# A convolution moved from TensorE to VectorE in a Mamba and mixture-of-experts kernel

### What is the reference?

```python
def mamba_block(x, Wi, bi, cw, cb, Wx, Wdt, bdt, A_log, D, Wo, bo, dt_rank, n):
    d_inner = A_log.shape[0]
    xr = x @ Wi.T + bi
    xs, res = jnp.split(xr, 2, axis=-1)
    xs = depthwise_conv1d(jnp.swapaxes(xs, 1, 2), cw, cb)
    xs = jax.nn.silu(jnp.swapaxes(xs, 1, 2))
    x_dbl = xs @ Wx.T
    dlt, B, C = jnp.split(x_dbl, [dt_rank, dt_rank + n], axis=-1)
    delta = jax.nn.softplus(dlt @ Wdt.T + bdt)
    A = -jnp.exp(A_log)
    y = selective_scan(xs, delta, A, B, C, D)
    y = y * jax.nn.silu(res)
    return y @ Wo.T + bo
```

### What does the change do?

All four convolutions of a stage are made by DVE. Batch 1 gets a plain projection of its first half (2 matmuls in place of 10), a padded row `zz[1]` and five DVE instructions, placed ahead of those of batch 0's first half. ACT's Silu for it now reads that result with one bias, and stands behind both batches' gates. The weights with folded taps, their transposes and the corrected biases for the edge tokens are gone from the part ahead of the stages.

```diff
     def act_layer(l):
-        return (... + both(f"z{l}") + of(0, f"zz{l}", f"conv{l}") + of(1, f"xs{l}")
-                + of(0, f"gate0{l}", f"gate1{l}") + of(1, f"conv{l}", f"gate0{l}", f"gate1{l}") + of(0, f"xs{l}") + ...
+        return (... + both(f"z{l}") + both(f"zz{l}") + of(0, f"conv{l}")
+                + of(0, f"gate0{l}", f"gate1{l}") + of(1, f"conv{l}", f"gate0{l}", f"gate1{l}", f"xs{l}") + of(0, f"xs{l}") + ...
...
-        winT = sb("winT", [P, NL, K + 2 * HF, P])
+        winT = sb("winT", [P, NL, 2 * HF, P])
...
-        WB = K + 2 * HF
+        WB = 2 * HF
...
-                        if x_ == 0:
-                            act.wait_ge(dve_done, at(dve_of, p, f"zztap{K - 1}{l}0"))
-                            act.activation(u[x_][:, 0, :], u[x_][:, 0, :], ACT.Silu, bias=cb_s[:, l, 0:1]).then_inc(act_done, 1)
-                            return
-                        act.wait_ge(pe_done, at(pe_of, p, f"xs{l}{x_}"))
...
+                        act.wait_ge(dve_done, at(dve_of, p, f"zztap{K - 1}{l}{x_}"))
+                        act.activation(u[x_][:, 0, :], u[x_][:, 0, :], ACT.Silu, bias=cb_s[:, l, 0:1]).then_inc(act_done, 1)
...
                     second_half(0)
-                    first_half(1)
                     gates(0)
                     second_half(1)
                     gates(1)
+                    first_half(1)
                     first_half(0)
                     rows_out(1)
...
-                        pe.wait_ge(act_done, at(act_of, p, f"xs{l}0" if x_ == 0 else f"gate0{l}1"))
+                        pe.wait_ge(act_done, at(act_of, p, f"xs{l}{x_}"))
...
-                    project(0, 0, K)
-                    for c in range(NC):
-                        for k in range(K):
-                            off = c * BANK + k
-                            ins = nc.tensor.matmul(ps[:, 4 + c, :], winT[:, l, k, :], xn[1][:, off:off + BANK],
-                                                   start=(k == 0), stop=(k == K - 1))
-                    ins.then_inc(pe_done, 1)
+                    for x_ in pair:
+                        project(x_, 0, 0)
...
-            for l in range(NL):
-                for k in range(K):
-                    nc.vector.tensor_scalar(wi_t[:, l * K + k, :], wi_n[:, l, 0, :], cw_s[:, l, 0, k:k + 1], None,
-                                            ALU.mult).then_inc(tap_scaled, 1)
...
-                    for edge in (zz[:, 0:PAD], zz[:, PAD + L:]):
+                    for edge in (zz[0][:, 0:PAD], zz[0][:, PAD + L:], zz[1][:, 0:PAD], zz[1][:, PAD + L:]):
                         nc.vector.memset(edge, 0.0).then_inc(dve_done, 1)
...
                     for x_ in pair:
                         conv(x_, 1, z[x_], "z", "tap")
-                    conv(0, 0, zz, "zz", "zztap")
+                    for x_ in (1, 0):
+                        conv(x_, 0, zz[x_], "zz", "zztap")
```

More of the change, by code:

```diff
@@ L74, in act_layer @@
     def act_layer(l):
-        return (both(f"sq{l}") + both(f"ln{l}", f"rstd{l}") + both(f"z{l}") + of(0, f"zz{l}", f"conv{l}") + of(1, f"xs{l}")
-                + of(0, f"gate0{l}", f"gate1{l}") + of(1, f"conv{l}", f"gate0{l}", f"gate1{l}") + of(0, f"xs{l}") + of(1, f"xd{l}") + of(0, f"xd{l}")
+        return (both(f"sq{l}") + both(f"ln{l}", f"rstd{l}") + both(f"z{l}") + both(f"zz{l}") + of(0, f"conv{l}")
+                + of(0, f"gate0{l}", f"gate1{l}") + of(1, f"conv{l}", f"gate0{l}", f"gate1{l}", f"xs{l}") + of(0, f"xs{l}") + of(1, f"xd{l}") + of(0, f"xd{l}")
                 + of(1, f"abs0{l}", f"abs1{l}", f"exp0{l}", f"log0{l}") + of(1, f"exp1{l}", f"log1{l}")
@@ L80, in dve_layer @@
     def dve_layer(l):
-        return (both(f"xn{l}") + of(0, f"edge0{l}", f"edge1{l}") + both(*[f"tap{k}{l}" for k in range(K)])
-                + of(0, *[f"zztap{k}{l}" for k in range(K)]) + of(1, f"relu0{l}", f"relu1{l}") + of(0, f"relu0{l}", f"relu1{l}")
+        return (both(f"xn{l}") + both(f"edge0{l}", f"edge1{l}") + both(*[f"tap{k}{l}" for k in range(K)])
+                + of(1, *[f"zztap{k}{l}" for k in range(K)]) + of(0, *[f"zztap{k}{l}" for k in range(K)]) + of(1, f"relu0{l}", f"relu1{l}") + of(0, f"relu0{l}", f"relu1{l}")
                 + of(0, f"delta0{l}", f"du0{l}", f"delta1{l}", f"du1{l}")
@@ L86, in pe_layer @@
     def pe_layer(l):
-        return (both(f"ms{l}") + both(f"z{l}") + of(0, f"zz{l}") + of(1, f"xs{l}") + both(f"res0{l}", f"res1{l}")
+        return (both(f"ms{l}") + both(f"z{l}") + both(f"zz{l}") + both(f"res0{l}", f"res1{l}")
                 + of(1, f"xp{l}") + of(0, f"xp{l}") + of(1, f"dt0{l}", f"dt1{l}") + of(0, f"dt0{l}", f"dt1{l}")
@@ L152, in program @@
         A_s = sb("A_s", [P, NL, HF, N])
-        bw = sb("bw", [P, NL, HF, K])
-        cbias = sb("cbias", [P, 2 * PAD + 1, NL, HF])
         w1_s = sb("w1_s", [P, EX, H])
@@ L194, in program @@
         Cn = work[:, 6 * HF * L:6 * HF * L + DEEP * BANK].rearrange("p (k t) -> p k t", t=BANK)
-        zz = work[:, 4 * HF * L:4 * HF * L + L + 2 * PAD]
+        zz = [work[:, (4 + x) * HF * L:(4 + x) * HF * L + L + 2 * PAD] for x in pair]
         otok, xtok = (tok[:, a:a + 2, :].rearrange("p x (t d) -> p x t d", d=D) for a in (0, 2))
@@ L211, in program @@
         vec_n = flat[0:NV, used:used + P]
-        wi_t = hs[:, :, :].rearrange("p r t -> p (r t)")[:, 0:NL * K * D].rearrange("p (t c) -> p t c", c=D)
         stat = [dBu[:, x, :] for x in pair]
@@ L228, in program @@
         act_const = sem("act_const")
-        tap_scaled = sem("tap_scaled")
         pe_w = sem("pe_w")
@@ L485, in _ @@
                                        bias=bi_s[:, l, 1:2]).then_inc(act_done, 1)
-                    act.wait_ge(pe_done, at(pe_of, p, f"zz{l}0"))
-                    act.activation(zz[:, PAD:PAD + L], banks(0, 2), ACT.Identity, bias=bi_s[:, l, 0:1]).then_inc(act_done, 1)
+                    for x_ in pair:
+                        act.wait_ge(pe_done, at(pe_of, p, f"zz{l}{x_}"))
+                        act.activation(zz[x_][:, PAD:PAD + L], banks(4 * x_, 2), ACT.Identity, bias=bi_s[:, l, 0:1]).then_inc(act_done, 1)
                     def second_half(x_):
@@ L642, in _ @@
                 for blk in range(WB):
[L643 to L647, removed]
+                    src = wi_n[:, l, blk, :]
                     nc.tensor.transpose(ps[:, l * WQ + blk // 4, P * (blk % 4):P * (blk % 4 + 1)], src, ident[:, :]).then_inc(pe_w, 1)
@@ L778, in gates @@
                     def gates(x_):
-                        for f, freed in enumerate(("zz" if x_ == 0 else "xs", "z")):
+                        for f, freed in enumerate(("zz", "z")):
                             pe.wait_ge(act_done, at(act_of, p, f"{freed}{l}{x_}"))
-                            project(x_, 2 * f, K + HF + f)
+                            project(x_, 2 * f, HF + f)
                     def low_rank(x_):
-                        pe.wait_ge(act_done, at(act_of, p, f"xs{l}0" if x_ == 0 else f"gate0{l}1"))
+                        pe.wait_ge(act_done, at(act_of, p, f"xs{l}{x_}"))
                         for c in range(NC):
@@ L804, in _ @@
                         pe.wait_ge(dve_done, at(dve_of, p, f"xn{l}{x_}"))
-                        project(x_, 2, K + 1)
-                    project(0, 0, K)
-                    for c in range(NC):
-                        for k in range(K):
-                            off = c * BANK + k
-                            ins = nc.tensor.matmul(ps[:, 4 + c, :], winT[:, l, k, :], xn[1][:, off:off + BANK],
-                                                   start=(k == 0), stop=(k == K - 1))
-                    ins.then_inc(pe_done, 1)
+                        project(x_, 2, 1)
+                    for x_ in pair:
+                        project(x_, 0, 0)
                     gates(0)
@@ L932, in _ @@
             nc.vector.tensor_copy(iota[:, :, :], iota_i[:, :, :]).then_inc(dve_const, 1)
[L934 to L942, removed]
             for l in range(NL):
@@ L964, in _ @@
             nc.vector.tensor_copy(rwT[:, :], ps[:, 1, 0:E]).then_inc(w_ready, 1)
-            dve.wait_ge(dve_const, 3 + 2 * len(inside) + NL * HF + 1)
+            dve.wait_ge(dve_const, 2 + NL * HF + 1)
             for p in range(0, NB // 2):
```

### What does the profiler show before the change?

The page is one execution under the profiler, slowest core; times in us unless marked ns, Lnnn a source line. Parts: engine busy times, 40 slices in busy tenths (PEclk is TensorE's granted clock), DMA queues, the critical chain, the costliest instruction groups (busy, mean ns, idle before and its releaser), DMA issues.

```text
span 1471.1 us, 16302 instructions
## 1 busy us (share of the span) xinstructions
PE 1324.0 (90%) x5376; PEld 817.8 (56%) x5376; DVE 1129.1 (77%) x1351; ACT 1024.8 (70%) x1784; POOL 909.0 (62%) x574
## 2 busy tenths in 40 slices
PE   5879999978999987999986999999599999789997
PEld 3345655435555536777632565553355555467774
DVE  3589999658999947856554999996599998487563
ACT  3678988467888854555466988875688986555554
POOL 1168888326889845565502888880388888545652
PEclk9989999988999997999998999999799999889998
DMA  5112222012232310000001232320133322000000
GB/s 157 33 50 87 97 90 94 15 33 58 89 96 88 94 36 0 1 1 0 1 29 32 83 90 94 94 72 0 32 86 94 93 87 72 0 1 1 1 1 29
DMA packets 52006, 77.60 MB, mean 53 GB/s; under 512 B 6257, under 2 KB 18514, under 8 KB 51922
## 3 DMA queue, kind: packets, MB, share of 16 engines
q1 hardware_dynamic: 51922, 76.56, 17.4%
HBM read 73.92 MB, written 2.62 MB: 52 GB/s over the span
## 4 chain that ended last, share of the span: by engine, by line
PE 56%; POOL 24%; DVE 8%; ACT 7%; issue 4%; SPq 0%; DMA 0%; POOLq 0%; DVEq 0%; ACTq 0%
POOL hs L429 22%; PE ps L866 19%; PE ps L757 14%; PE ps L709 7%; PE ps L774 3%; PE ps L811 2%; PE ps L789 2%; PE ps L692 2%; PE ps L742 2%; DVE hs L1054 2%; POOL last L425 2%; ACT dBu L464 1%; ACT dBu L466 1%; PE ps L858 1%; PE ps L672 1%
## 5 line engine op out<-in xcount | busy, mean ns | idle before, releaser
L429 POOL TENSOR_TENSOR hs<-hs,work 128x1024 f32<-128x1024 f32 x256 | 607.9, 2376 | 65.4 <-DVE hs L1054 56.6
L757 PE MATMUL ps<-hs,ident 128*128 128x512 f32 x1024 | 491.9, 605 | 15.4 <-POOL hs L429 15.3
L551 ACT ACTIVATE tok<-work,A_s 128x512 f32<-128x512 f32 x512 | 341.6, 714 | 76.5 <-DVE hs L1054 67.4
L540 ACT ACTIVATE dBu<-sp,BT 128x256 f32<-128x256 f32 x768 | 330.9, 494 | 36.0 <-DVE sp L1026 36.0
L709 PEld LDWEIGHTS ps<-ident,dBu 128*128 128x128 f32 x2048 | 239.9, 142 | 143.7 <-issue 115.9
L1054 DVE TENSOR_TENSOR_SCAN hs<-tok,ps 128x512 f32<-128x512 f32 x256 | 298.3, 1207 | 25.6 <-PE ps L709 17.5
L1054 DVE TENSOR_TENSOR_SCAN hs<-tok,last,ps 128x512 f32<-128x512 f32 x256 | 313.4, 1266 | 5.1 <-PE ps L709 4.6
L709 PE MATMUL ps<-ident,dBu 128*128 128x128 f32 x2048 | 268.2, 274 | 12.9 <-ACT dBu L540 11.3
L434 POOL TENSOR_TENSOR glo<-dBu,ghi 128x512 fp32r<-128x512 f32 x144 | 189.3, 1315 | 143.4 <-ACT ghi L607 143.4
L757 PEld LDWEIGHTS ps<-hs,ident 128*128 128x128 f32 x1024 | 177.1, 191 | 167.2 <-issue 134.5
L866 PE MATMUL ps<-xhi,w_parts 128*128 128x512 f32 x576 | 195.6, 421 | 2.5 <-ACT dBu L615 2.2
(11 more groups left out here) (146 smaller groups left out, 1249.6 us busy)
## 6 DMA issues: line engine op xcount, KB each, us to landing
work<-C_rows SPq DMA_DIRECT2D x256, 256.0 KB, 3.1
tok<-in_L_attn_x SPq DMA_DIRECT2D x4, 512.0 KB, 5.3
w_s<-in_L_ffn_w SPq DMA_DIRECT2D x2, 1024.0 KB, 9.0
out<-tok SPq DMA_DIRECT2D x4, 512.0 KB, 3.4
dBu<-in_L_attn_in_proj_w SPq DMA_DIRECT2D x1, 512.0 KB
C_rows<-hs SPq DMA_DIRECT2D x8, 64.0 KB, 1.9
w_s<-in_L_ffn_sw SPq DMA_DIRECT2D x3, 128.0 KB, 4.4
dBu<-in_L_attn_out_proj_w SPq DMA_DIRECT2D x1, 256.0 KB
```

The source lines that it names most:

```text
L429: nc.gpsimd.tensor_tensor(slot(hC, k), slot(hs, k), Cn[:, k % DEEP, :].unsqueeze(1).broadcast_to([P, HF, BANK]), ALU.mult).then_inc(hC_rea ...
L540: act.activation(dBu[:, k % DEEP, b * HF * P:(b + 1) * HF * P], duT[x_][c][:, b // 2, b % 2, :], ACT.Copy, scale=BT[:, x_, c * BLOCKS + b, ...
L551: act.activation(slot(dA, k)[:, f, :], delta[x_][:, f, c * BANK:(c + 1) * BANK], ACT.Exp, scale=A_s[:, l, f, n:n + 1]).then_inc(dA_ready, 1)
L757: ins = nc.tensor.matmul(ps[:, 2 + f, :], ident[:, :], slot(hC, k)[:, f, :], start=False, stop=n == N - 1)
```

### How fast was the old version?

| | |
|---|---|
| time, median of 3 runs | 1474.5 us (1473.82 to 1475.0) |
| time of the profiled execution | 1472.93 us |
| its span | 1471.1 us |
| mean granted clock of PE | 0.958 |
| PE busy | 1324.0 us (90%) |
| DVE busy | 1129.1 us (77%) |
| ACT busy | 1024.8 us (70%) |
| POOL busy | 909.0 us (62%) |
| chain that ended last | PE 56%, POOL 24%, DVE 8%, ACT 7%, issue 4% |

### Faster or slower?

The edit cost 0.65% of the run time.

The kernel after took 1483.79 us (median of 5 runs, 1481.42 to 1487.07), the kernel before 1474.5 us (median of 5, 1473.3 to 1475.0): a ratio of 1.0065 with a 95% interval of 1.0047 to 1.0083, so slower by 0.65%, or 9.3 us. The profiled execution after took 1487.07 us, the slowest of its five, with a span of 1485.3 us against 1471.1.

What follows compares the result with a forecast made beforehand. The prediction took stage heads as bound first by TensorE, then, after the change, by DVE's row delaying batch 0's low-rank product. 1474.5 + 15.2 - 3.1 + 2 = 1488.6 us, between 1480 and 1498.

Steps and rivals of the forecast that it cites:

- The cause: Stage heads: a fourth convolution adds 6.0 us to DVE's row, so batch 0's convolution ends at 59.1 us, not 53.1.
- TensorE's time: Stage heads: the 6.9 us freed on TensorE becomes idle time in front of batch 1's low-rank product.
- The loss of a stage: Each head: batch 0's low-rank product starts at 60.4 us instead of 56.6, losing 3.8 us; four stages, +15.2 us.
- The part ahead of the stages: Once, before the stages: ten tap scalings and four of six weight evictions leave the path, transposes keep some; -3.1 us.
- The clock: Low-rank products: some 8 us idle may lower TensorE's clock; up to 3.5 us a stage, counted 0.5, +2 us.
- The rival: Behind the heads: softplus and C rows set scan start, absorbing 3.8 us; 1471.4 us; chance 0.04 for over 0.2% faster.

Runs made afterwards that it cites:

- the second profile of the kernel after: The changed kernel, with nothing altered, run and profiled once more; 1485.09 us (4 runs), ratio 1.0072 to the kernel before.

### Why was the prediction right?

**The cause.** The kernel became slower because DVE took on a fourth convolution of 6.0 us (0.75 + 5.25) in each stage, and its row then set when the low-rank product of batch 0 could start. A head, from a stage's first convolution to its first full-rank product, grew from 24.87 us to 28.71 or a little more, so the four together by 15.5 to 16.0 us in two profiles. With nothing but the fourth convolution's one multiply and four multiply-adds added on DVE, as dummies, to the kernel before, the heads grew to 30.2 to 31.7 us and the time to 1496.9 us. In the changed kernel the shorter part ahead of the stages gave some of it back: 7.2 us by the medians without and with that part kept, 3.2 and 6.6 us by the start of the first convolution in two profiles. The medians show what is left, 9.3 us (ratio 1.0065).

**TensorE's time.** The prediction said that the 6.9 us taken from TensorE in each stage would become idle time. It did: TensorE idled 8.01 us ahead of the low-rank products in each stage. With eight dummy matmuls put back into that gap the heads were 28.7 us in every stage, and the time, 1486.8 us, was no better than without them.

**The loss of a stage.** It was put at 3.8 us, from 6.0 us more on DVE's row less the 2.2 us by which batch 0's convolution used to be early. Measured: 28.71 - 24.87 = 3.84 us. With two of the five taps of the moved convolution left out, 2.62 us of DVE, the first head fell to 26.07 us, by 2.64, which shows that DVE's row is the limit. Four stages were put at 15.2 us and came to 15.5 to 16.0.

**The part ahead of the stages.** This is the term that was mis-sized: -3.1 us was predicted, from DVE's ten scalings and the evictions of weights. Where that part was kept as before and all else changed, the kernel took 1492.3 us against 1485.1, so it is worth 7.2 us there. The start of the input transposes came 3.4 to 3.8 us earlier, near what was thought (16.10 and 15.71 us for 19.48). What the term left out is TensorE's rate behind that point, on the way from there to the first convolution. That way took 15.68 us before, at a granted clock of 0.78, and 15.96 us at 0.73 with the part kept. In one profile of the changed kernel it took 15.83 us, so nothing came on top and the first convolution was 3.2 us early; in the other it took 12.85 us at 1.00. So some 3 of the 7 us come from the clock, and not in every execution; what decides which, no run shows.

**The clock.** A fall was foreseen and came: in the first stage after the gap the granted clock was 0.50, the lower level, 1.2 GHz, and the products that follow took 10.15 us for 6.92:

```profile
51.00:57.00 6.00, 5.91 (x7) 2.10 (x8) 4.70 (x4) 1.19 (x2) 0.00 (x0) 0.50 0.00 0
```

(Length; busy PE, PEld, DVE, ACT, POOL; granted clock; DMA.) The heads of the changed kernel are only 0.6 us longer in all than those with the gap filled, where 2 us was allowed, since the slow product is batch 1's, and batch 0's convolution and Silu end near the time at which it does. The Trainium skill, page "TensorE: Matmul & The Clock Gate", section "What's actually happening", says that "the default state is throttled, and activity releases the throttle"; the trace agrees, 0.50 behind the gap of 8.01 us, and 1.00 through all four heads with the gap filled.

**The sum.** The terms 15.2 - 3.1 + 2 gave 1488.6 us, a loss of 14.1. Measured was 1483.8, a loss of 9.3, inside the range of 1480 to 1498. The miss is mostly the part ahead of the stages (7 us given back for 3.1) and the clock (0.6 us lost for 2). The heads' 15.5 to 16.0 less 7 is 8.5 to 9.0; the medians lost 9.3 and, taken once more, 9.9 us. That the two are so near is in part luck: in the two profiles 1.4 and 3.4 us more were lost outside the heads and the part ahead, and nothing shows what they are.

**The way to a faster kernel.** The rival was that softplus and the C rows, not the low-rank products, set the start of the scan, so that a longer head would be absorbed. They did not: the way from the first full-rank product to the transposes of the first scan inputs took 21.03 us before (60.03 to 81.06) and 21.04 after (61.17 to 82.21), so the head's loss was passed on whole.

### What carries over to other kernels?

Before work is moved from the busiest engine to a less busy one, look at the stretch where it lies and count both rows: here TensorE was the busiest over the span (90% against 77%), but in the heads DVE's row of three convolutions was only 2.2 us from being the limit, and 6.0 us was put on it. What work leaves an engine is worth only the slack that the other row still has. The same holds for an idle gap that lowers TensorE's clock: it cost 1.5 to 3.0 us a stage where the product behind it was waited for, and 0.6 us over all four stages where that product had time to spare.

### What did the runs show of the hardware?

TensorE's 16 transposes of the inputs, ahead of the first stage, were busy 1.97 us in the second profile of the kernel after and 3.68 us in the first, and in both the granted clock of that stretch stands at 1.00. The windows of the two (length; busy PE, PEld, DVE, ACT, POOL; granted clock; DMA), first profile first:

```profile
16.10:21.84 5.74, 3.68 (x17) 3.28 (x17) 0.00 (x0) 3.05 (x4) 0.00 (x0) 1.00 1.08 326
```

```profile
15.71:19.78 4.07, 1.97 (x17) 1.73 (x17) 0.00 (x0) 2.94 (x4) 0.00 (x0) 1.00 1.09 343
```

With the changed kernel's part ahead of the stages kept as before they took 3.67 us, and there the clock stands at 0.50:

```profile
19.52:25.25 5.73, 3.67 (x16) 3.27 (x16) 0.00 (x0) 3.04 (x4) 0.00 (x0) 0.50 0.76 210
```

So 3.68 us fits the lower level; whether the 1.00 of the first profile is wrong, or something else slowed them there, was not found.

A dip of the clock near the start of the first scan came and went between profiles. From 31 to 40 us behind the first full-rank product the granted clock was 1.00 before and in the first profile after, and 0.81 in the second one after, in which the fourth pair of scans on DVE started 36.57 us behind that product, against 34.78 before and 35.56 in the first one after. The windows before and in the second profile after:

```profile
91.03:100.03 9.00, 8.71 (x43) 5.38 (x42) 8.69 (x12) 9.00 (x20) 8.64 (x9) 1.00 0.27 89
```

```profile
88.27:97.27 9.00, 8.63 (x33) 4.74 (x32) 7.01 (x9) 7.80 (x17) 7.03 (x7) 0.81 0.27 76
```

So the clock is not all of that difference. In sum, what lies behind the heads (from each first full-rank product to the next stage's first convolution or the end) took 1336.5 us before, 1337.9 and 1339.9 us after, and 1332.8 to 1340.4 us over all eight profiles; whether the change has a part in this stays open.
